# An embedding and interaction kernel: one one-hot of a phase on ScalarE, table low parts from PSUM, product writes and last reads on other queues

### Which function is being tuned?

```python
e = jnp.stack([tbl_0[ids[:, 0]], ..., tbl_25[ids[:, 25]]], axis=1)
combined = jnp.concatenate([dense[:, None, :], e], axis=1)
interactions = jnp.einsum('bfd,bgd->bfg', combined, combined)
z = jnp.concatenate([dense, interactions[:, _TRIU_I, _TRIU_J]], axis=1)
h = jnp.concatenate([z, dense], axis=1)
h = jnp.maximum(h @ W_top1 + b_top1, 0.0)
h = jnp.maximum(h @ W_top2 + b_top2, 0.0)
y = h @ W_top3
```

### What was edited?

Of the 16 one-hots of a phase, ScalarE makes number (1, 1) from phase 1 on, as relu(1 - |id - q|) in two instructions. In phase 0 the one-hots are written in rows padded to 258 elements as in all other phases, where before they were written without gaps. For the tables 2 to 9 ScalarE also copies the loaded table into `ps_tr` in two halves, and VectorE subtracts the high part from that copy in PSUM; the copies of the ids out of `ps_tr` are moved ahead of them. Of the products of every second tile of a phase, two of the four writes are issued by ScalarE (before, in the last phase alone). Of the last phase's reads of chunk 2, four are issued by GpSimd; VectorE makes both parts of the last chunks 0 and 1.

```diff
-        def onehot_of(n, e, count):
-
-            if n == 0:
-                return onehot[0:VP, e % OH].rearrange("p x s -> p (x s)")[:, 0:count * NS].rearrange("p (x s) -> p x s", s=NS)
-            return onehot[0:VP, e % OH, 0:count, 0:NS]
...
         def load_wide(engine, n):
-            engine.wait_ge(s_onehot, entry(n, 0, 0))
+            engine.wait_ge(s_onehot, made_by_vector(entry(n, 0, 0) - 1))
+            if n > 1:
+                engine.wait_ge(s_onehot_s, n - 1)
...
# sync engine
-                    write_products(sp, T, range(2) if T == TILES - 1 else range(4))
+                    write_products(sp, T, range(2) if T % TP else range(4))
...
# gpsimd, behind all gathers
+            read_pairs(pool, PHASES - 1, 2, 0, LAST_BY_GPSIMD, s_last_in)
...
# tensor, pick
-                    pe.wait_ge(s_onehot, e + 1)
+                    if n > 0 and (k, q) == BY_SCALAR:
+                        pe.wait_ge(s_onehot_s, n)
+                    else:
+                        pe.wait_ge(s_onehot, made_by_vector(e))
...
# vector, one_hot
-                    nc.vector.tensor_scalar(onehot_of(n, e, count),
+                    nc.vector.tensor_scalar(onehot[0:VP, e % OH, 0:count, 0:NS],
...
# vector, split_piece
+                if FIRST_VIA_PSUM <= i < NX:
+                    for h in range(2):
+                        half = slice(h * 4 * P, (h + 1) * 4 * P)
+                        dve.wait_ge(s_raw_ps, 2 * (i - FIRST_VIA_PSUM) + h + 1)
+                        nc.vector.tensor_tensor(table[0:VP, i, LO, half], ps_tr[0:VP, h, :],
+                                                table[0:VP, i, HI, half].bitcast(F32), ALU.subtract
+                                                ).then_inc((s_lo_half, s_lo)[h], 1)
+                    return
...
-                one_hot(n, 1, range(n == 0, 6))
+                one_hot(n, 1, [q for q in range(n == 0, 6) if n == 0 or (1, q) != BY_SCALAR])
...
-            low_pairs(PHASES - 1, range(3))
+            for k in range(2):
+
+                rows = slice(0, CHUNK_ROWS[k])
+                dve.wait_ge(s_pairs_in[k], 16 * READS[k] * PHASES)
+                copy(pairs_t[rows, HI, k, :], pairs_f[rows, k, :]).then_inc(s_last_hi, 1)
+                dve.wait_ge(s_last_hi, k + 1)
+                nc.vector.tensor_tensor(pairs_t[rows, LO, k, :], pairs_f[rows, k, :],
+                                        pairs_t[rows, HI, k, :].bitcast(F32), ALU.subtract).then_inc(s_pairs_lo, 1)
+            low_pairs(PHASES - 1, range(2, 3))
...
# scalar, split_piece
+                if FIRST_VIA_PSUM <= i < NX:
+
+                    for h in range(2):
+                        if i > FIRST_VIA_PSUM:
+                            act.wait_ge((s_lo_half, s_lo)[h], i - FIRST_VIA_PSUM if h == 0 else i)
+                        copy(ps_tr[0:VP, h, :], raw(i)[0:VP, h * 4 * P:(h + 1) * 4 * P]).then_inc(s_raw_ps, 1)
...
+            def one_hot(n):
+
+                k, q = BY_SCALAR
+                e = entry(n, k, q)
+                act.wait_ge(s_wide, 16 * n)
+                if n == 1:
+                    act.wait_ge(s_const, 3)
+                act.wait_ge(s_eaten, e - OH + 1)
+                at = onehot[0:VP, e % OH, :, 0:NS]
+                nc.scalar.activation(at, ids_wide[0:VP, FIRST_OF[k]:FIRST_OF[k] + WIDE, :], ACT.Abs,
+                                     bias=minus_vocab[0:VP, :]).then_inc(s_distance, 1)
+                act.wait_ge(s_distance, n)
+                nc.scalar.activation(at, at.bitcast(F32), ACT.Relu, bias=one[0:VP, :], scale=-1.0).then_inc(s_onehot_s, 1)
...
# scalar, the phases (at their start)
+                else:
+                    one_hot(n)
                 empty_picks(n, 0)
...
# scalar, the end of a phase
                 empty_products(act, copy, S, T1, 0)
                 empty_products(act, copy, S, T1, 2)
-                if n == PHASES - 1:
-                    write_products(act, T1, range(2, 4))
+                write_products(act, T1, range(2, 4))
                 high_dense(n)
-            read_pairs(act, PHASES - 1, 2)
-            high_pairs(PHASES - 1)
+            read_pairs(act, PHASES - 1, 2, LAST_BY_GPSIMD)
+            high_pairs(PHASES - 1, range(2, 3))
```

More of the change, by code:

```diff
@@ L62 @@
 SPLIT_READ = 16
+FIRST_VIA_PSUM = 2
 M1, M2 = H1 // P, H2 // P
@@ L94, in entry, with made_by_vector @@
     return (n * NK + k) * VQ + q
+BY_SCALAR = (1, 1)
+LAST_BY_GPSIMD = 4
+def made_by_vector(e):
+    return e + 1 - max(0, (e - entry(0, *BY_SCALAR)) // (NK * VQ))
 def reads_of(chunk):
@@ L127, in dlrm_tower @@
         vocab_f = sb("vocab_f", [P, VQ], F32)
+        minus_vocab = sb("minus_vocab", [P, 1], F32)
+        one = sb("one", [P, 1], F32)
         ids_all = sb("ids_all", [P, TILES, len(VOCAB)], I32)
@@ L186, in dlrm_tower @@
         s_onehot = sem("s_onehot")
+        s_distance = sem("s_distance")
+        s_onehot_s = sem("s_onehot_s")
+        s_raw_ps = sem("s_raw_ps")
+        s_lo_half = sem("s_lo_half")
+        s_last_hi = sem("s_last_hi")
+        s_last_in = sem("s_last_in")
         s_eaten = sem("s_eaten")
@@ L283, in write_products, with read_pairs @@
                                  prod[64 * (p // 2) + p % 2:64 * (p // 2) + M:2, p % 2].rearrange("r c g -> r (c g)")).then_inc(s_z, 16)
-        def read_pairs(engine, n, chunk):
+        def read_pairs(engine, n, chunk, first=0, count=None, done=None):
             engine.wait_ge(s_z, 64 * TP * (n + 1))
@@ L288, in read_pairs @@
                 engine.wait_ge(s_pairs_lo, 3 * (n - 1) + chunk + 1)
-            for c, r0, rows, at in reads_of(chunk):
+            for c, r0, rows, at in reads_of(chunk)[first:count]:
                 engine.dma_start(pairs_f[at:at + rows, chunk, :].rearrange("k (a g) -> k a g", g=GT),
                                  z[n, :, r0:r0 + rows, c, :].rearrange("a r g -> r a g")
-                                 ).then_inc(s_pairs_in[chunk], 16)
+                                 ).then_inc(done or s_pairs_in[chunk], 16)
         def load_wide(engine, n):
-            engine.wait_ge(s_onehot, entry(n, 0, 0))
+            engine.wait_ge(s_onehot, made_by_vector(entry(n, 0, 0) - 1))
+            if n > 1:
+                engine.wait_ge(s_onehot_s, n - 1)
             if n == 1:
@@ L417, in pick @@
                                                     table[0:VP, FIRST_OF[k] + x, part, q * D:(q + 1) * D],
-                                                    onehot_of(n, e, WIDE)[:, x, :],
+                                                    onehot[0:VP, e % OH, x, 0:NS],
                                                     start=(q == 0 and part == HI and x % 2 == 0),
@@ L428, in turn @@
                 if i < 2:
-                    pe.wait_ge(s_ids_t, 2)
+                    pe.wait_ge(s_lo, NX)
                 else:
@@ L585, in low_pairs @@
                     rows = slice(0, CHUNK_ROWS[k])
-                    dve.wait_ge(s_pairs_hi, 3 * n + k + 1)
+                    dve.wait_ge(s_pairs_hi, 3 * n + (1 if n == PHASES - 1 else k + 1))
                     nc.vector.tensor_tensor(pairs_t[rows, LO, k, :], pairs_f[rows, k, :],
@@ L612, in _ @@
             copy(vocab_f[:], vocab_i[:]).then_inc(s_const, 1)
+            nc.vector.memset(one[:], 1.0)
             dve.wait_ge(s_ids, 16)
@@ L616, in _ @@
             dve.wait_ge(s_const, 2)
+            q = BY_SCALAR[1]
+            nc.vector.tensor_scalar(minus_vocab[:], vocab_f[:, q:q + 1], -1.0, None, ALU.mult).then_inc(s_const, 1)
             split_piece(0)
@@ L696, in empty_picks, with high_pairs @@
                 last.then_inc(s_picked, 1)
-            def high_pairs(n):
-                for k in range(3):
-                    rows = slice(0, CHUNK_ROWS[k])
-                    act.wait_ge(s_pairs_in[k], 16 * READS[k] * (n + 1))
+            def one_hot(n):
[10 more added lines that the diff above has]
+                nc.scalar.activation(at, at.bitcast(F32), ACT.Relu, bias=one[0:VP, :], scale=-1.0).then_inc(s_onehot_s, 1)
+            def high_pairs(n, ks=range(3)):
+                for k in ks:
+                    rows = slice(0, CHUNK_ROWS[k])
+                    if n == PHASES - 1:
+                        act.wait_ge(s_last_in, 16 * LAST_BY_GPSIMD)
+                        act.wait_ge(s_pairs_in[k], 16 * (READS[k] * (n + 1) - LAST_BY_GPSIMD))
+                    else:
+                        act.wait_ge(s_pairs_in[k], 16 * READS[k] * (n + 1))
                     if n == 0 and k == 1:
@@ L735, in _ @@
                     split_piece(1)
-            split_piece(2)
-            split_piece(3)
-            split_piece(4)
             rest = PHASES * NX * TP - P
@@ L745, in _ @@
             act.dma_start(ids_d[P:, :], ids_t[0:rest, 1, :]).then_inc(s_ids_d, 16)
+            split_piece(2)
+            split_piece(3)
+            split_piece(4)
             for n in range(PHASES):
```

### Where does the old version spend its time?

One profiled execution on the slowest core, in us unless ns is written; L12 is line 12 of the kernel. 1 busy time (PEld: TensorE's weight loads), 2 busy tenths in 40 slices (PEclk: granted clock), 3 DMA queues, 4 the chain that ended last, 5 costly groups with the idle time before them and its releaser, 6 DMA issues.

```text
span 381.6 us, 9901 instructions
## 1 busy us (share of the span) xinstructions
PE 341.8 (90%) x4266; PEld 327.7 (86%) x4266; DVE 243.1 (64%) x271; ACT 130.9 (34%) x255; POOL 255.5 (67%) x263
## 2 busy tenths in 40 slices
PE   3498729999999999999999999999999999999556
PEld 2397728989999899989998999989998999899456
DVE  2878355994579664975499457956497549912212
ACT  4641715025512353115502551235312450255112
POOL 6888777777777777777777777777777777710000
PEclk9998975999999999999999999999999999999858
DMA  8992433433333423442333333432344234301110
GB/s 225 266 260 64 126 128 96 108 80 124 96 100 83 128 67 101 107 111 77 102 104 84 126 93 102 88 124 70 99 107 125 62 102 109 71 21 40 50 26 1
DMA packets 42048, 38.63 MB, mean 101 GB/s; under 512 B 31188, under 2 KB 33364, under 8 KB 42006
## 3 DMA queue, kind: packets, MB, share of 16 engines
q1 hardware_dynamic: 32361, 20.88, 20.0%
q0 software_dynamic: 8192, 16.79, 15.8%
q10 hardware_dynamic: 1453, 0.34, 0.4%
HBM read 32.39 MB, written 5.59 MB: 100 GB/s over the span
## 4 chain that ended last, share of the span: by engine, by line
PE 44%; DVE 27%; POOL 19%; issue 5%; DMA 2%; ACTq 2%; ACT 0%
DVE onehot L569 25%; POOL arrived L374 19%; PE ps L454 17%; PE ps L447 11%; PE ps L416 7%; PE ps_tr L433 7%; PE ps L509 2%; ACTq L290 1%; DVE pairs_t L587 1%; DMA arrived<-in_tbl_dram,ids_all 1%; DMA z_scratch<-prod 1%; DMA ids_all<-in_ids_dram 1%; ACTq L282 0%; DVE prod L248 0%; DVE h L672 0%
## 5 line engine op out<-in xcount | busy, mean ns | idle before, releaser
L374 POOL DMA_INDIRECT arrived<-in_tbl_dram,ids_all x256 | 254.7, 995 | 79.5 <-issue 77.4
L569 DVE TENSOR_SCALAR onehot<-ids_wide,vocab_f 125x1280 fp32r<-125x1280 f16 x128 | 179.4, 1456 | 30.2 <-DMA ids_wide<-ids_scratch 24.5
L416 PE MATMUL ps<-onehot,table 125*128 125x256 f32 x1280 | 169.4, 291 | 14.0 <-DVE onehot L569 9.4
L416 PEld LDWEIGHTS ps<-onehot,table 125*128 125x128 f32 x1280 | 160.1, 194 | 22.2 <-DVE onehot L569 15.4
L447 PE MATMUL ps<-cols 128*52 128x52 f32 x2048 | 56.3, 217 | 1.2 <-ACT cols L237 1.2
L447 PEld LDWEIGHTS ps<-cols 128*52 128x52 f32 x2048 | 53.3, 132 | 3.8 <-ACT cols L237 1.8
L237 ACT COPY cols<-ps_tr 128x384 f32<-128x384 f32 (+1 forms) x80 | 42.7, 580 | 29.9 <-PE ps_tr L433 29.4
L694 ACT COPY cols<-ps 128x768 f32<-128x768 f32 (+3 forms) x32 | 22.7, 768 | 75.6 <-PE ps L416 72.6
L248 DVE COPY prod<-ps 116x416 f32<-116x416 f32 x32 | 18.8, 591 | 46.2 <-PE ps L447 41.0
L433 PE MATMUL ps_tr<-ident,arrived 128*128 128x128 f32 x272 | 40.1, 284 | 8.6 <-DMA arrived<-in_tbl_dram,ids_all 7.2
L454 PE MATMUL ps<-pairs_t,w 120*128 120x256 f32 (+1 forms) x288 | 41.9, 296 | 4.0 <-DVE pairs_t L587 4.0
(11 more groups left out here) (41 smaller groups left out, 83.7 us busy)
## 6 DMA issues: line engine op xcount, KB each, us to landing
z_scratch<-prod SPq DMA_DIRECT2D x62, 84.5 KB
ids_wide<-ids_scratch SPq DMA_DIRECT2D x7, 640.0 KB
arrived<-in_tbl_dram,ids_all POOLq DMA_INDIRECT x256
raw_c<-in_tbl_dram SPq DMA_DIRECT2D x6, 448.0 KB
arrived<-in_r_dense_features_dram SPq DMA_DIRECT2D x16, 64.0 KB
raw_a<-in_tbl_dram SPq DMA_DIRECT2D x2, 448.0 KB
raw_d<-in_tbl_dram SPq DMA_DIRECT2D x2, 448.0 KB
pairs_f<-z_scratch SPq DMA_DIRECT2D x40, 16.0 KB
```

Source lines behind the costliest of these rows:

```text
L374: pool.indirect_dma_start(arrived[:, T % RING, a, :], None, tables[f], bass.IndirectOffsetOnAxis(ids_all[:, T, f:f + 1], 0)).then_inc(s_ro ...
L416: last = nc.tensor.matmul(group_half(k, x), table[0:VP, FIRST_OF[k] + x, part, q * D:(q + 1) * D], onehot_of(n, e, WIDE)[:, x, :], start=( ...
L569: nc.vector.tensor_scalar(onehot_of(n, e, count), ids_wide[0:VP, FIRST_OF[k]:FIRST_OF[k] + count, :], vocab_f[0:VP, q:q + 1], None, ALU.is ...
```

### What were the times without the change?

| | |
|---|---|
| time, median of 3 runs | 382.04 us (381.31 to 382.12) |
| the profiled execution: time | 383.55 us |
| its span | 381.6 us |
| TensorE matmul busy | 341.8 us (90%) |
| VectorE busy | 243.1 us (64%) |
| ScalarE busy | 130.9 us (34%) |
| GpSimd busy | 255.5 us (67%) |
| mean granted TensorE clock | 0.958 of full speed |

### Faster or slower?

Run time went up by 3.1%.

The changed kernel takes 393.13 us (median of 4 runs, 391.17 to 394.41) against 381.68 us before (380.81 to 382.12): a ratio of 1.0313, 95% interval 1.0281 to 1.0345, 11.45 us slower. The profiled execution took 394.41 us, its span is 392.6 us; the granted clock, 0.963 of full speed, is about that of before (0.958).

What follows compares the result with a forecast made beforehand. From the second phase on, a loop of VectorE and TensorE was taken to set the period. Phases +6, start-up +3.5 and end -1 summed to +8.5 us on 381.68 us before: predicted 390 us, range 382.5 to 395.

Steps and rivals of the forecast that it cites:

- The one-hots would start 2.4 us later in each phase: Phase end: VectorE waits for ScalarE's two writes and high part, so one-hots start near 153.4 instead of 150.96, 2.4 us later.
- The one-hot given to ScalarE takes 1.46 us from each phase: From the second phase on: VectorE makes one of its twelve one-hots fewer, 1.46 us less per phase.
- Net about +1.0 us a phase, +6 in six phases: Phases 2 to 7: the later start less the one-hot saved, about +1.0 us each, +6 together.
- The start-up, +3.5 us: Phase 1: VectorE's remaining one-hots start some 4 to 6 us later, of which 1.46 come back: +3.5 us.
- The first pick, put 5 to 6 us later: Phase 0: with slower one-hots and ScalarE copying eight tables twice, the pick ends 5 to 6 us later.
- The second tile's earlier arrival works against it: Phase 0: the second tile, for which TensorE waited 7.0 us, arrives earlier, against the pick's later end.
- The tail, -1 us: Kernel's end: four reads of 0.3 to 0.4 us leave ScalarE's queue, VectorE makes two chunks whole: about -1 us.
- The strongest other side: Writes' issue hides behind four one-hots made ahead, seven phases keep 1.46 us, start-up evens out: about 371 us; faster 0.15.

### Why was the prediction right?

The prediction was 390 us with a range of 382.5 to 395; the kernel took 393.13 us, against 381.68 before. The main cause of the loss is an order in ScalarE's list: the two product writes stand ahead of the high part of the dense columns, for which VectorE's low part and then its one-hots wait. With these two lines swapped and all else as changed, the kernel took 376.21 us, 16.9 us less, and 1.5% less than the one before (0.9852 of it, 0.9807 to 0.9897). The sum was 6 us in the phases, 3.5 at the start and -1 at the end, 8.5 in all; the spans show 5.6, 6.8 and -1.45, 11.0 in all. What it missed lies in the start-up.

- *The one-hots would start 2.4 us later in each phase.* Right. From the start of the last product copy to the next one-hot VectorE took 1.37 us before and 3.72 after, 2.35 more. The three times from which it was summed (two writes 1.56, high part 0.76, low part 0.69 us) measured 1.62, 0.78 and 0.70. With the writes alone added to the kernel before, the period rose from 41.21 to 43.64 us, and the time to 398.18 us.
- *The one-hot given to ScalarE takes 1.46 us from each phase.* Right: the period is 43.64 us with the writes alone and 42.15 with the whole change, 1.49 less. With the order mended it is 39.83 us, 1.38 below that of before; the pick, TensorE's products of one-hots and tables, then goes at TensorE's own pace (160 matmuls in 19.68 us), so a little less than the 1.46 arrives. ScalarE's one-hot took two instructions of 1.37 us and was no wait in the chain.
- *Net about +1.0 us a phase, +6 in six phases.* Measured 42.15 - 41.21 = 0.94 us, +5.6.
- *The start-up, +3.5 us: the remaining one-hots of phase 1 start 4 to 6 us later, and 1.46 come back.* The mechanism was right and the size was off: +6.8 us by the end of phase 1. The fifth one-hot of phase 1 started 8.64 us later (76.85 us instead of 68.21), of which 1.8 came back. VectorE's last product copy of phase 0 came 5.49 us later (72.32 instead of 66.83), and the writes and dense columns behind it took 3.15 us more, as the two writes took 2.40 us there, not 1.6. With both changes of phase 0 undone (one-hots without gaps, all tables subtracted in SBUF) the kernel took 385.87 us, 7.3 less. The one-hots written with gaps took 1.54 us instead of 0.89 and hold 5.4 us of it (387.76 us with these alone undone); the table copies to PSUM hold the other 1.9. The first pick, put 5 to 6 us later, let TensorE turn to the first gathered tile 7.6 us later (49.45 us instead of 41.85). What the sum left out was a second round: the late VectorE puts off the loading of the next phase's ids (issued at 55.92 us instead of 46.02), VectorE's copies of the first tile's products stand in its list behind the one-hots that need these ids (65.03 instead of 54.94), and its work up to the last product copy behind those.
- *The second tile's earlier arrival works against it.* It came earlier, and TensorE's wait of 7.0 us for it went away, but the path that ends phase 0 had moved to VectorE, so this gave nothing: TensorE came to that tile only at 61.46 us, and before it had begun on it at 56.67. With both changes of phase 0 undone the tile was waited for again (5.27 us) and the time was still shorter, 385.87 us.
- *The tail, -1 us.* Measured -1.45 us, from the last product copy to the end.
- *The strongest other side: that the writes' issue hides behind the four one-hots made ahead, about 371 us.* It did not hide. TensorE eats those four in 5.03 us, VectorE begins the next 3.72 us after its copy, and from then on both run at VectorE's 1.46 us a one-hot. TensorE's own pace is 5.03 / 4 = 1.26 us, so VectorE cannot catch up: here the ring of four would cover a late start only if its maker were faster than its eater afterwards. Where the order lets the writes run beside VectorE, the kernel does come to 376.21 us, with the loss from the slower phase 0 still in it.

The Trainium skill, page "DMA: Bandwidth & Descriptors", section "Issuing engines are not separate DMA queues", says that issuing DMAs on several engines saves only the sequencer's time to start them, which it calls usually small beside the transfer. The trace agrees on what is saved: SP's share fell from four writes in 3.09 us to two in 1.55. It shows as well that this time is not small where an engine that computes pays it: ScalarE's 1.62 us a phase stood on the critical path (an issue took 0.78 us, and after the last one 2.61 us passed until the products had landed).

What stays open: the phase-0 figures differ by some 2 us between profiled executions (the second tile's turn began at 56.67 us in the kernel before and at 54.60 in that kernel with the writes alone), so the split of the start-up's 7.3 us into 5.4 and 1.9 is no finer than that. TensorE's clock has a part in it: in the kernel before, after the wait of 7.0 us for the second tile, the granted clock was 0.50 of full speed from 56 to 62 us (the lower level, 1.2 GHz), and that tile's 128 product matmuls took 5.27 us at a mean of 0.58; in the changed kernel, and with both changes of phase 0 undone, they took 3.30 us at 1.00. ScalarE's one-hot was not taken away by itself; its gain is read from the periods.

### What carries over to other kernels?

A DMA issue moved to a computing engine took 0.8 us of that engine's list here: look at what stands behind it, and who waits for that, before asking how busy the engine is (ScalarE was busy 40% of the span and still held the phase). Put what another engine waits for ahead of what only the memory waits for. And a slower form chosen to spare a neighbour pays only where the neighbour ends the path: here the gathers sped up and nobody was waiting for them any more.

### What did the runs show of the hardware?

GpSimd's gathers, 0.94 us each undisturbed, took up to 3.46 us in phase 0 before. Not only the one-hots written without gaps went with that: subtractions with both inputs in SBUF did, too. In the timeline before:

```profile
13.57 3.46 POOL L374 DMA_INDIRECT arrived<-in_tbl_dram,ids_all  x1 [0.30 <-issue]
13.86 2.35 DVE L580 TENSOR_TENSOR table<-raw_d,table 125x1024 fp32r<-125x1024 f32 x2
```

And after, where two tables are still subtracted in SBUF before the first one-hot (with gaps):

```profile
9.47 1.23 DVE L611 TENSOR_TENSOR table<-raw_a,table 125x1024 fp32r<-125x1024 f32 x1 [0.80 <-ACT table L727]
9.80 1.72 POOL L393 DMA_INDIRECT arrived<-in_tbl_dram,ids_all  x1 [0.30 <-issue]
...
10.61 5.90 DVE L592 TENSOR_SCALAR onehot<-ids_wide,vocab_f 125x1280 fp32r<-125x1280 f16 x4
...
11.82 0.95 POOL L393 DMA_INDIRECT arrived<-in_tbl_dram,ids_all  x1 [0.30 <-issue]
```

The gather beside the subtraction took 1.72 us, the one beside the one-hots with gaps 0.95; beside the subtractions from PSUM (16.43 to 19.1 us) they took 0.94 to 0.95. Beside one-hots without gaps alone (32.19 to 37.1 us before) they took 1.29 to 1.58. In the first 45 us 24 gathers were recorded before, 32 after, and 29 in the changed kernel with only the one-hots of phase 0 as before. The Trainium skill, page "SBUF — State Buffer", section "Who interferes with whom", says that a VectorE instruction with two SBUF inputs contends with GpSimd instructions that read SBUF, and that copies, casts and tensor-scalar operations in their two-port modes contend with GpSimd altogether. The gathers agree with the first; they agree with the second if the one-hots without gaps ran in such a mode, which no run here shows.
